# Mixer and experts in one stage: forty expert blocks read from a snapshot of twelve batches

## The diff under test

The two stages become one. After twelve batches VectorE works out a first table from the rows counted so far, which holds 40 full blocks (`N_EARLY`), and these blocks come first; the other 32 come from a second table, made of the final counts less the blocks already taken. The mixer's steps end with the last batch's scan; what is left of the routers of batches 13 and 14 follows at once, and that of batch 15 is spread over the first 20 blocks, which are written out for that. The buffers of the blocks are laid over those of the mixer, and the transposed rows use one PSUM bank instead of two. The bodies of the block functions are otherwise those of before.

```diff
+SNAP = 12
+N_EARLY = (SNAP * 2 * L - E * (BLK - 1)) // BLK
...
-        mixer_block(nc, g)
-        experts_block(nc, g)
+        mixer_and_experts_block(nc, g)
...
+        hs = [[g.tap_x[n][:, q, :] for n in range(2)] for q in range(2)]
+        w_up = [[g.h[q][n][:, 0:2 * H] for n in range(2)] for q in range(2)]
+        sig = [x_sloped, bc_sloped[:, :].rearrange("p (j n) -> p j n", j=2)]
+        act_t = [xn[:, :, :].rearrange("p c d -> p (c d)").rearrange("p (j n) -> p j n", j=2),
+                 g.h_t[:, :].rearrange("p (j n) -> p j n", j=2)]
+        yb = [csb[0][:, NS * q:NS * (q + 1), :] for q in range(DEEP)]
+        ysum = [csb[0][:, NS * (DEEP + q):NS * (DEEP + q + 1), :] for q in range(2)]
...
+        ps_turn = g.psum[2][:, 0:BLK]
+        ps_down = [g.psum[n][:, 0:NS * D] for n in (3, 1)]
+        ps_table = (ps_u, ps_t)
+        ps_lin, ps_gate = (g.psum[4], g.psum[6]), (g.psum[5], g.psum[7])
...
+        STD_AT, NORM_AT, MODULATE_AT, H2_AT, GATE_AT, CHOOSE_AT, EXP_AT = 1, 2, 1, 5, 6, 7, 8
+        RANK_AT, PLACE_AT, TABLE_AT, ROWS_AT, SCATTER_AT, PAD_AT, HEAD = 9, 10, 11, 13, 13, 16, 20
...
-            for b in range(-2, NB + 3):
+        def steps(eng, step, first, end):
+            for b in range(first, end):
...
+        def blocks(eng, work, extra=None):
+            for i in range(HEAD):
+                work(i, i // DEEP, i % DEEP)
+                if extra:
+                    extra(i)
+            with eng.Fori(HEAD // DEEP, NBLK // DEEP - 1) as r:
+                for q in range(DEEP):
+                    work(DEEP * r + q, r, q)
+            for i in range(NBLK - DEEP, NBLK):
+                work(i, i // DEEP, i % DEEP)
...
+            steps(sp, step, -2, NB)
+            sp.wait_ge(rows_ready, 1)
+            for q in range(2):
+                sp.wait_ge(scattered[q], FREE + 16 * 2 * NC * SNAP // 2)
+            for i in range(DEEP):
+                load_block(i, 0, i)
             sp.dma_start(g.gates2[:, :, :], g.mod_rows[:, MB_GB].partition_broadcast(P)).then_inc(gates2_loaded, 16)
-            pad_lists(sp, 0)
-            sp.wait_ge(gates2_loaded, 16)
+            for i in range(DEEP, PAD_AT + E):
+                load_block(i, i // DEEP, i % DEEP)
+                if i == PAD_AT:
+                    sp.wait_ge(ends_ready, 1)
+                if i >= PAD_AT:
+                    pad_list(i - PAD_AT)
+            with sp.Fori((PAD_AT + E) // DEEP, N_EARLY // DEEP) as r:
+                for q in range(DEEP):
+                    load_block(DEEP * r + q, r, q)
+            sp.wait_ge(padded, 16 * E)
+            sp.wait_ge(rows_ready, 2)
             for q in range(2):
                 sp.wait_ge(scattered[q], FREE + 16 * 2 * NC * NB // 2)
+            with sp.Fori(N_EARLY // DEEP, NBLK // DEEP) as r:
+                for q in range(DEEP):
+                    load_block(DEEP * r + q, r, q)
+            sp.wait_ge(gates2_loaded, 16)
+            for q in range(DEEP):
+                sp.wait_ge(written[q], 16 * NS * NBLK // DEEP)
...
+                if b == NB - 1:
+                    scatter(*at(b, r, q, -2), (0, 1))
...
-                if has(b, -2):
+                if has(b, -2) and b < NB - 1:
...
+            steps(pool, step, -2, NB)
+            scatter(*at(NB, NB // 2, 0, -3), (2, 3))
+            scatter(*at(NB, NB // 2, 0, -2), (0, 1, 2, 3))
+            def last_turns(i):
+                if i == MODULATE_AT:
+                    modulate2(*at(NB, NB // 2, 0, -1))
+                if SCATTER_AT <= i < SCATTER_AT + NC:
+                    scatter(*at(NB, NB // 2, 0, -1), (i - SCATTER_AT,))
+            blocks(pool, send_block, last_turns)
...
+            last = at(NB, NB // 2, 0, -1)
+            steps(act, step, -2, NB)
+            high_parts(1, 0, 1)
+            gates(0, 0, 0)
+            def work(i, r, q):
+                if more(i, 2):
+                    high_parts(*ahead(i, r, q, 2))
+                if more(i, 1):
+                    gates(*ahead(i, r, q, 1))
+                if not isinstance(i, int) or i:
+                    weigh(*ahead(i, r, q, -1))
+            def last_turns(i):
+                if i == STD_AT:
+                    inverse_std(mv2, log2, rstd2, var2_ready, log2_ready, rstd2_ready, xn2_ready, NB - 1)
+                if i == H2_AT:
+                    copy_h2t(*last)
+                    copy_ext(*last)
+                if i == EXP_AT:
+                    router_exp(*last)
+            blocks(act, work, last_turns)
+            weigh(NBLK - 1, NBLK // DEEP - 1, DEEP - 1)
...
+            last = at(NB, NB // 2, 0, -1)
+            steps(pe, step, -2, NB)
+            turn(1, 0, 1)
+            rank(*at(NB, NB // 2, 0, -2))
+            up(0, 0, 0)
+            def work(i, r, q):
+                if more(i, 2):
+                    turn(*ahead(i, r, q, 2))
+                if more(i, 1):
+                    up(*ahead(i, r, q, 1))
+                down(i, r, q)
+            def last_turns(i):
+                if i == H2_AT:
+                    h2_tr(*last)
+                if i == GATE_AT:
+                    gate(*last)
+                if i == RANK_AT:
+                    rank(*last)
+                if i == ROWS_AT:
+                    turn_table(2)
+            blocks(pe, work, last_turns)
...
+                if b == SNAP + 1:
+                    early_counts()
+                if b == SNAP + 2:
+                    early_table()
+                if b == NB - 1:
+                    read_rows(1, 0, N_EARLY)
...
+                if b == NB - 1:
+                    low_parts(0, 0, 0)
...
+            last = at(NB, NB // 2, 0, -1)
+            steps(dve, step, -2, NB)
+            list_rows(*at(NB, NB // 2, 0, -2))
+            residual(*last)
             low_parts(1, 0, 1)
+            norm2_stats_and_place(NB - 1, *at(NB, NB // 2, 0, -2), True, True)
             targets(0, 0, 0)
             glu(0, 0, 0)
-            rounds(dve, step)
-
+            def work(i, r, q):
+                if more(i, 2):
+                    low_parts(*ahead(i, r, q, 2))
+                if more(i, 1):
+                    targets(*ahead(i, r, q, 1))
+                    glu(*ahead(i, r, q, 1))
+                add_bias(i, r, q)
+            def last_turns(i):
+                if i == NORM_AT:
+                    normalise2(*last)
+                if i == CHOOSE_AT:
+                    softplus_and_choose(None, NB - 1, False, True)
+                if i == PLACE_AT:
+                    list_rows(*last)
+                    norm2_stats_and_place(None, *last, False, True)
+                    dve.wait_ge(rank_used, NB)
+                    dve.tensor_copy(ends[:, :], g.run[:, :]).then_inc(ends_ready, 1)
+                if i == TABLE_AT:
+                    late_table()
+                if i == ROWS_AT:
+                    read_rows(2, N_EARLY, NBLK)
+            blocks(dve, work, last_turns)
```

More of the change, by code:

```diff
@@ L561, in mixer_block @@
         gates2_loaded = sem("gates2_loaded")
-        ends_ready, padded = sem("ends_ready"), two_sems("padded")
-        table_ready, table_turned = sem("table_ready"), sem("table_turned")
+        ends_ready, padded = sem("ends_ready"), sem("padded")
+        table_ready, table_turned, rows_ready = sem("table_ready"), sem("table_turned"), sem("rows_ready")
+        base_ready, target_ready = sem("base_ready"), sem("target_ready")
+        xb_loaded = [sem(f"xb_loaded{q}") for q in range(DEEP)]
+        w1_loaded = [sem(f"w1_loaded{q}") for q in range(DEEP)]
+        t_done, hs_hi, hs_ready = sem("t_done"), sem("hs_hi"), sem("hs_ready")
+        w_hi, w_ready = sem("w_hi"), sem("w_ready")
+        gate_up, lin_up = sem("gate_up"), sem("lin_up")
+        sig_ready, act_ready = sem("sig_ready"), sem("act_ready")
+        down_done, sum_ready, yb_ready = sem("down_done"), sem("sum_ready"), sem("yb_ready")
+        written = [sem(f"written{q}") for q in range(DEEP)]
         always = g.always
         block = ctx.enter_context(nc.Block())
-        def steps(eng, step):
-            for b in range(-2, NB + 3):
+        def steps(eng, step, first, end):
+            for b in range(first, end):
                 step(b, b // 2, b % 2)
@@ L583, in up_to, with ahead, more, conv_over @@
             return min(b + k, NB) if isinstance(b, int) else b + k
[L585 to L592, removed]
+        def blocks(eng, work, extra=None):
[8 more added lines that the diff above has]
+                work(i, i // DEEP, i % DEEP)
+        def ahead(i, r, q, lag):
+            return i + lag, r + (q + lag) // DEEP, (q + lag) % DEEP
+        def more(i, k):
+            return not isinstance(i, int) or i + k < NBLK
+        def conv_over(eng):
+            eng.wait_ge(xc_done, 2 * NB)
+            eng.wait_ge(bc_done, NB)
+            eng.wait_ge(u2_done, 2 * NB)
+            eng.wait_ge(xc_ready, 2 * NB)
+            eng.wait_ge(bc_ready, NB)
+            eng.wait_ge(xn_ready, NB)
+            eng.wait_ge(xt_done, NB)
```

(170 more changed lines are left out.)

233 lines of the change are left out of this document (31 added, 202 removed).

## What the kernel has to compute

```python
x = L0_attn_u                                     # 16 batches x 512 tokens x 128, float32
h = _layernorm(x) * (1 + ca) + sa
x = x + ga * _L0_attn_ref(h, ...)                 # projections, causal convolution, scan in 4 chunks, gelu, norm
h = _layernorm(x) * (1 + cb) + sb
x = x + gb * _L0_ffn_ref(h, ...)
...
# _L0_ffn_ref: softmax over 8 experts, the best two of them weighted
gate_logits = einsum('btd,ed->bte', x, Wg)
for e in range(8):
    a, b = split(einsum('btd,hd->bth', x, W1[e]) + b1[e])     # 128 -> 2 x 256
    out = out + (a * sigmoid(b) @ Wo.T + bo) * comb[..., e]
```

## The kernel as it stood

| what | value |
|---|---|
| median of 3 runs | 701.62 us (700.88 to 704.62) |
| the profiled execution's own time | 701.56 us |
| its span in the profile | 699.8 us |
| TensorE busy | 587.6 us (84%) |
| VectorE busy | 553.1 us (79%) |
| ScalarE busy | 479.3 us (68%) |
| GpSimd busy | 430.7 us (62%) |
| sends to `pair_out` (GpSimd) | 144, mean 1010 ns |
| sends to `lists` (GpSimd) | 128, mean 1029 ns |
| GpSimd `xm` from `xn` and `mb` | 16, mean 1557 ns |

### One profiled run, no edit

How to read it: one execution, slowest core, us unless ns; L and a number is a source line. 1 busy time by engine, 2 the same in 40 slices (tenths; PEclk the granted TensorE clock), 3 DMA queues, 4 the chain that set the end, 5 groups by cost and what they waited for, 6 DMA issues and landing times. The chain is left out here.

```text
span 699.8 us, 18221 instructions
## 1 busy us (share of the span) xinstructions
PE 587.6 (84%) x5034; PEld 511.5 (73%) x5034; DVE 553.1 (79%) x2152; ACT 479.3 (68%) x1229; POOL 430.7 (62%) x456
## 2 busy tenths in 40 slices
PE   6679999999999999999999963079999999999300
PEld 3467888878788887888788753079999999989300
DVE  2646898899889888998898775468998989989275
ACT  2576787878777787878787742068888888878300
POOL 2112327767676766677668667617777777767574
PEclk9879999999999999999999965579999999999755
DMA  6152335444442543444334621367777777767199
GB/s 211 56 152 99 116 93 153 142 135 119 157 135 86 175 157 118 131 136 156 105 108 148 166 73 43 108 166 190 208 195 203 207 197 200 201 186 193 43 385 334
DMA packets 89654, 108.19 MB, mean 155 GB/s; under 512 B 11330, under 2 KB 66244, under 8 KB 87540
## 3 DMA queue, kind: packets, MB, share of 16 engines
q1 hardware_dynamic: 70708, 81.68, 40.9%
q0 software_dynamic: 8768, 18.24, 7.6%
q10 hardware_dynamic: 10112, 7.49, 3.3%
HBM read 77.27 MB, written 23.80 MB: 144 GB/s over the span
## 5 line engine op out<-in xcount | busy, mean ns | idle before, releaser
L1635 POOL DMA_INDIRECT pair_out<-yb,target x144 | 145.5, 1010 | 60.5 <-issue 45.3
L718 POOL DMA_INDIRECT lists<-ext,pos x128 | 131.7, 1029 | 34.8 <-issue 34.1
L791 ACT ACTIVATE seg<-csb,cs 128x128 f32<-128x128 f32 x256 | 81.5, 391 | 24.9 <-DVE wts L1250 24.1
L90 PE MATMUL bank<-hs_hi,w_up_hi 128*128 128x256 f32 x288 | 88.4, 307 | 0.6
L92 PE MATMUL bank<-hs_hi,w_up_lo 128*128 128x256 f32 x288 | 81.9, 284 | 0.0
L91 PE MATMUL bank<-hs_lo,w_up_hi 128*128 128x256 f32 x288 | 81.8, 284 | 0.0
L1710 PE MATMUL bank<-wo_sb,act_t 128*128 128x128 f32 x576 | 76.6, 276 | 2.9 <-DVE act_t L1754 2.9
L90 PE MATMUL bank<-tap_x_hi,h_hi 128*128 128x256 f32 x256 | 74.6, 292 | 0.0
L92 PE MATMUL bank<-tap_x_hi,h_lo 128*128 128x256 f32 x256 | 73.3, 286 | 0.0
L91 PE MATMUL bank<-tap_x_lo,h_hi 128*128 128x256 f32 x256 | 73.2, 286 | 0.0
L1710 PEld LDWEIGHTS bank<-wo_sb,act_t 128*128 128x128 f32 x576 | 70.6, 192 | 3.5 <-DVE act_t L1754 1.8
(11 more groups left out here) (259 smaller groups left out, 1752.9 us busy)
## 6 DMA issues: line engine op xcount, KB each, us to landing
w1b<-w SPq DMA_DIRECT2D x72, 258.0 KB
csb<-cs_rows SPq DMA_DIRECT2D x16, 1024.0 KB, 4.7
xb<-lists SPq DMA_DIRECT2D x72, 132.0 KB
pair<-pair_out SPq DMA_DIRECT2D x16, 512.0 KB, 9.9
ecs<-ecs_rows SPq DMA_DIRECT2D x32, 192.0 KB
xa<-u SPq DMA_DIRECT2D x16, 256.0 KB, 4.6
xr<-u SPq DMA_DIRECT2D x16, 256.0 KB
c_both<-bc_t SPq DMA_DIRECT2D x32, 128.0 KB
```

What stands on the lines that cost most here:

```text
L90: pe.matmul(out, left_hi, right_hi, start=start, stop=False)
L718: pool.indirect_dma_start(out=g.lists, out_offset=bass.IndirectOffsetOnAxis(ap=pos[q][:, k, c:c + 1], axis=0), in_=ext[:, c, :], in_offset ...
L791: last = act.activation(seg[c % 2][:, h, :], csb[q][:, m, :], ACT.Relu, bias=cs[q][:, m:m + 1])
L1635: pool.indirect_dma_start(out=g.pair_out, out_offset=bass.IndirectOffsetOnAxis(ap=target[q][:, s:s + 1], axis=0), in_=yb[q][:, s, :], in_o ...
```

## Timing with the edit

Slower: a run takes 0.84% more time than it did.

The merged kernel is slightly slower: 707.54 us median (703.8 to 710.8, 12 runs) against 701.04 us (698.74 to 704.62, 12 runs), a ratio of 1.0084 with a 95% interval of 1.0063 to 1.0105. The two profiled executions have spans of 703.4 and 699.8 us. That 3.6 us can be followed in the traces; the medians lie 6.5 us apart, and the other 3 us are spread between executions that no trace shows. (The profiled execution of the merged kernel took 705.19 us, 2.4 us less than its median.)

The account below looks back on a forecast made before the run. GpSimd was taken to bound the blocks: start 433 us, its scatters, modulation and sends to 646, idle 3, early table 1, then 38 after the last send and 1.8 from span to time: 690, less 2: 688 us, range 678 to 697.

Parts of the forecast that it names:

- GpSimd bounds the blocks: In the expert blocks, GpSimd is full: one send every 1.31 us, two per block, hardly waiting for ScalarE's rows.
- 16 scatters, the modulation and 144 sends as one chain: On GpSimd from batch 14's positions: 16 scatters 20 us, two modulating operations 3 us, 144 sends 190 us, reaching 646 us.
- sends that are written out instead of looped: In the blocks written out for the last router: 2 us off the total, from 690 to 688 us.
- The chain starts at 433 us: Batch 14's positions, ready at 427.8 us before, come about 5 us later, behind first blocks' conversions and four scatters.
- the early table costs 1 us: In the mixer, working out the early table adds 1 us, from 649 to 650 us.
- 3 us of idle GpSimd among the blocks: Among the blocks, the last router's VectorE operations and four ScalarE table loads leave GpSimd idle 3 us: 649 us.
- 11 us of small operations: The last batch's router puts about 11 us of small VectorE operations among the blocks.
- What follows the last send stays at 38 us: From the last send to the kernel's end, the time remains 38 us as before.
- The way to a slower kernel: Router chains and table loads stop all engines, mixer slows, gap's 35 us given back: about 704 us; slower chance 0.03.

## Looking back

### Why the prediction was wrong

**The main cause.** The kernel did not get faster because GpSimd, which issues indirect DMAs one at a time every 1.27 us, bounds the blocks, and the change takes none of its work away and hardly any of its idle time: counting what exceeds the usual 0.30 us in its long gaps from 420 us on, there were 23.8 us before and 21.5 us after. The first send to `pair_out` came 22.0 us earlier. Of that, 10.2 us went to the last batch's eight list scatters and 2.9 us to its modulation, both of which used to run in the gap and now stand between sends. Another 6.5 us went to waits behind the last batch's router and the second table. That left 2.4 us at the last send. It got slower because GpSimd's drain at the end of the merged stage ended 9.06 us after the last send instead of 3.00. Without that drain the merged kernel took 700.07 us, ratio 0.9989 to the kernel before; with the second table worked out and read four blocks later 703.2 us, ratio 1.0006; with both 695.92 us, ratio 0.9940 (0.9911 to 0.9970). The change thus has a gain of 0.6% in it, about 4 us, and these two things turned it into a loss of 0.8%. Of the 4 us about 1.4 come from a drain that the kernel before still has and could lose too, which no run tried.

**GpSimd bounds the blocks: right.** Both traces show it issuing for tens of blocks with no gap over 0.6 us. With four blocks sent twice, the stretch from first to last send grew by 9.3 us for 10.2 us of DMAs. TensorE is close behind: it can start a block's last products every 2.52 us, and GpSimd needs 2.54 us for two sends. The Trainium skill, "DMA: Bandwidth & Descriptors", section "SWDGE vs HWDGE vs iDMA", says that for DMAs issued from GpSimd a processor of that engine computes the descriptors in software; the trace agrees in so far as GpSimd is busy for at least 0.96 us with each.

**16 scatters, the modulation and 144 sends as one chain: right in kind.** The sum put the last send's end at 648 us; it was 658.1. Of these 10.1 us, 2.9 are the later start and 6.2 the idle time, both below. Another 2 us were taken off for sends that are written out instead of looped, and no run shows that saving: in the merged kernel the 40 written-out sends took 1014 ns on average and the looped ones 1007, with the same 0.30 us between them. The sends and scatters themselves came out 1 us shorter than reckoned.

**The chain starts at 433 us, and the early table costs 1 us: mis-sized by 3 us.** The chain began with batch 14's scatters at 436.9 us, not 434. The mixer was already 3.0 us late at the residual of batch 14 (406.9 against 403.9 us), and that lateness grew from 0.8 to 3.0 us over the two steps that hold the early counts and the early table. (From the residual of batch 12 to that of batch 14 it is 44.9 us in both executions of the kernel before and 47.1 to 48.7 us in the six of the merged kernel and its variants.) Four scatters of batch 13 were put ahead of batch 14's modulation, which then began 5.6 us later than before (417.6 against 412.0 us), and TensorE's transposes, the norm and the router's choice all stood behind it in program order.

**3 us of idle GpSimd among the blocks: mis-sized.** Its long waits there add up to 9.2 us beyond the usual 0.30 us each, against 2.3 us in the kernel before. The second table's chain alone cost at least 4 us, as moving it behind block 15 showed. The prediction had read from VectorE's 137 busy us in 160 that there was little slack, and still spread its 11 us of small operations as if most would fit; but with four buffers a chain of 3.5 us (15 operations) in one place runs through the whole ring, and TensorE's 2.52 us per block against GpSimd's 2.54 leave nothing to catch up with.

**What follows the last send stays at 38 us: the step that failed.** It was 39.3 us before, since the last send ended at 660.5 and not at 662 us, and 45.4 us after. The join itself is unchanged (36.0 and 36.1 us). The difference is GpSimd's drain, 9.06 us behind the last send instead of 3.00, and no term of the sum held it. Without it the change would still have missed the forecast, since the ratio was then 0.9989: the drain made a loss out of no change, and the idle time and the late start took the gain. In all, 10 us at the last send and 7 us behind it make the 17 us between the span that the forecast of 688 us meant, 686, and the measured 703.4; the median lies another 2.4 us above that execution.

The way to a slower kernel that the prediction named was that the router's chains and table loads stop all engines until the gap's whole 35 us are given back, at about 704 us. That number came near the measured one by luck. Waits took 6.5 us of a head start of 22.0; GpSimd's own moved work took 13.1, and the drain, which this way did not have either, 6.0.

### What to carry to other kernels

Before a gap is filled, ask which engine's work runs in it: here the apparently idle 35 us held GpSimd's list scatters, and what bounds the next stage was that same engine. Put a side chain where its engine's consumer has a backlog, not where its inputs first become ready; that one move was worth 4 us or more. And read a stage's end from the last useful instruction to the first of the next stage: the cost of a barrier or a drain can change with the program, and with four blocks sent twice it hid 7.5 us of a loss of 9.3.

### What the runs showed of the hardware

The length of GpSimd's drain was not foreseen, and its law is open. It ended 9.06 us after the last send in the merged kernel, 9.05 us with a drain added after 112 scatters, 9.05 us with the second table made later, and 1.56 us with eight sends more. In the kernel before it ended 3.00 us after the last send, and 3.01 us where the mixer's own drain was left out. The drain added after 112 scatters ended 1.7 us after the last of them. It is not the landing of data: in the merged kernel the last data had landed 7.8 us before the drain ended. Where the stage's drain was left out, the join's own drain ended 9.07 us after GpSimd's last addition, although no DMA had been issued from GpSimd for 28 us, and 0.08 us after it where the stage's drain had run before. That reads as a debt of work which the first drain behind the sends pays, wherever it stands; a drain ahead of the sends did not lessen it. In the join it was hidden, but only just: it ended at 695.0 us of 695.2. The debt does not go by the number of DMAs alone, since 272 of them left 9.06 us in the merged kernel and 3.01 in the kernel before without the mixer's drain. The Trainium skill, "VectorE: DVE Perf Modes", section "The DRAIN you can't avoid", tells of boilerplate drains of about 12 ns on all five engines, from the preamble and postamble of a program. The drains here belong to lines of the kernel itself and are not those: at the merged stage's end SyncE's took 7 ns, and GpSimd's, whose record begins 5.2 us ahead of the last send's end, 14.3 us.
